# GpSimd takes rounding and subtraction steps from VectorE, and the front of a two-layer decoder is reordered

### What does this kernel compute?

```python
x = x + attn0(ln(x))    # 16 heads of 16; weights ternary: clip(round(W / mean|W|), -1, 1)
                        # input, q, k, v, softmax, y and output rounded to 127 steps
                        # of their own maximum (act_quant)
x = x + xattn0(ln(x), ctx, ctx)   # 32 query heads of 8, 8 key/value heads
x = x + moe(ln(x))      # 64 experts, top 8 by softmax over the top 8 logits, and a shared
                        # expert; silu(gate) * up, inner width 64
x = x + attn1(ln(x))    # 16 heads, causal, plain weights
x = x + xattn1(ln(x), ctx)        # latent attention: its weights fold into A (query side)
                                  # and N (output side)
x = x + ffn1(ln(x))     # weights through float8_e4m3, inner width 768, silu(gate) * up

def act_quant(x):
    scale = 127.0 / clip(max(abs(x), axis=-1), EPS)
    return clip(round(x * scale), -128, 127) / scale
```

### What was edited?

- The sums of weight magnitudes go from VectorE to ScalarE (`Abs` with an accumulator).
- The ternary weights of q, k and v are kept as two matrices (`above`, and `below` with -1), each made by one VectorE instruction straight from the raw weights, and the product runs over both, with twice the matmuls. `below` lies in the last expert staging buffer, whose first load now waits for the v product.
- GpSimd takes: the rounding of q and k; the scaling and rounding of the probabilities, now into the buffer `kq`; the last multiply of y; the subtraction of the maximum for half 1 of the cross attention, for which ScalarE copies the scores out of PSUM first; the low halves of the last network's hidden values.
- The routing row is formed from two exponentials (all logits, and the logits without the top 8) whose difference is the top 8, with its sum by an accumulator.
- The order of the calls is changed on all engines in the front, the causal and latent layers and the last network. In the front 41 filler matmuls stand where 60 stood.
- The chunks of the last network reuse four semaphores; the routing picks have one semaphore for each half.

```diff
 # GpSimd
             def dequantize_qk(u):
+                ints = E[u][:, 0:2 * D]
+                pool.wait_ge(S.a_qkmul, u + 1)
+                pool.tensor_scalar(ints, ints, MAGIC, MAGIC, ALU.add, ALU.subtract).then_inc(S.a_qkint, 1)
                 pool.wait_ge(S.a_qkint, u + 1)
...
+            def quantize_probs(u, h):
+                pool.wait_ge(S.a_exp[u], hcount(0, h))
+                pool.wait_ge(S.a_s_ps[u], hcount(0, 1))
+                pool.tensor_scalar(half(kq[u], h), half(E[u], h), 127.0, MAGIC, ALU.mult, ALU.add).then_inc(S.a_w[u], 1)
+
+            def dequantize_y(u):
+                pool.wait_ge(S.a_yint, u + 1)
+                pool.tensor_tensor(g16(qkv[u][:, 0:D], HD), g16(E[u][:, 0:D], HD), b3(T[u].b, HD), ALU.mult).then_inc(S.a_yn, 1)
+
+            def cross_sub(u, c):
+                pool.wait_ge(S.x_raw, count(c, u))
+                pool.tensor_tensor(g16(half(E[u], 1), SEQ), g16(half(E[u], 1), SEQ), b3(half(T[u].rmax, 1), SEQ), ALU.subtract).then_inc(S.x_psub, 1)
...
+            def ffn_hidden_lo(n):
+                pool.wait_ge(S.f_h_hi, n + 1)
+                if n >= FGU:
+                    pool.wait_ge(S.f_s2, n - FGU + 1)
+                pool.tensor_tensor(f_lo[n % FGU], f_h[n % FGU], f_hi[n % FGU], ALU.subtract).then_inc(S.f_h_lo, 1)
 # ScalarE
+            def magnitude(m):
+                act.wait_ge(l0_loaded[m], 16)
+                act.activation(half(PT_flat[m % 2], m // 2).rearrange("p (c n) -> p c n", c=DC), l0raw[:, m], ACT.Abs, accum_out=wmag[:, m:m + 1]).then_inc(S.mags, 1)
...
+            def cross_copy(u, c):
+                act.wait_ge(S.x_max, count(c, u))
+                copy(half(E[u], 1), half(psW[u], 1)).then_inc(S.x_raw, 1)
 # TensorE
                 for c in range(DC):
-                    last = pe.matmul(psW[u][:, lo:hi], qiT[u][:, c], tern[:, c, lo:hi], start=(c == 0), stop=(c == DC - 1))
+                    for w in (above, below):
+                        last = pe.matmul(psW[u][:, lo:hi], qiT[u][:, c], w[:, c, lo:hi], start=(c == 0 and w is above), stop=(c == DC - 1 and w is below))
 # VectorE
-                dst = ternp if m == 3 else tern[:, :, m * D:m * D + D]
                 o.mine("w")
-                o.step(("t", m), dve.tensor_scalar(dst, l0raw[:, m], wlow[:, m:m + 1], None, ALU.is_lt))
-                o.mine(("t", m))
-                dve.scalar_tensor_tensor(dst, l0raw[:, m], wup[:, m:m + 1], dst, ALU.is_gt, ALU.subtract).then_inc(S.tern_ready, 1)
+                if m < 3:
+                    dve.tensor_scalar(below[:, :, m * D:m * D + D], l0raw[:, m], wlow[:, m:m + 1], -1.0, ALU.is_lt, ALU.mult)
+                    dve.tensor_scalar(above[:, :, m * D:m * D + D], l0raw[:, m], wup[:, m:m + 1], None, ALU.is_gt).then_inc(S.tern_ready, 1)
...
-            def quantize_probs(u, h):
+            def probs_sums(u, h):
                 dve.wait_ge(S.a_exp[u], hcount(0, h))
                 o.step((u, h, "l"), dve.tensor_reduce(half(T[u].l, h), g16(half(E[u], h), SEQ), AX.X, ALU.add))
-                o.mine((u, h, "l"))
-                dve.tensor_scalar(half(E[u], h), half(E[u], h), 127.0, MAGIC, ALU.mult, ALU.add).then_inc(S.a_w[u], 1)
...
             causal_v(1)
-            add(2)
             causal_less_max(0, 0)
             causal_less_max(0, 1)
-            subtract(2)
             causal_less_max(1, 0)
             causal_less_max(1, 1)
             causal_y(0)
-            guard(2)
-            add(3)
+            add(2)
             causal_y(1)
             causal_out(0)
+            latent_in(0)
+            causal_out(1)
+            subtract(2)
+            guard(2)
```

More of the change, by code:

```diff
@@ L483, in cross_scores @@
                 if c:
[L484 to L488, removed]
+                    pe.wait_ge(S.x_pt[u], hcount(0, 1))
+                for h in range(2):
+                    for b in range(2):
+                        last = pe.matmul(psW[u][64 * b:64 * b + 64, 512 * h:512 * h + 512], opT[u][64 * h:64 * h + 64, c, 64 * b:64 * b + 64],
+                                         kx[c][u][64 * h:64 * h + 64, b], start=True, stop=True)
+                    last.then_inc(S.x_s_ps[u], 1)
             def cross_probs_T(u, c, h):
-                probs_T(u, h, S.x_sub[u], hcount(c, h), S.x_pt_ps[u])
+                if h:
+                    probs_T(u, h, S.x_psub, count(c, u), S.x_pt_ps[u])
+                else:
+                    probs_T(u, h, S.x_sub[u], c + 1, S.x_pt_ps[u])
             def cross_attend(u, c, h):
@@ L534, in _ @@
             attention_qk(1)
-            fold_g_piece(1)
             attention_v(0)
             attention_v(1)
+            fold_g_piece(0)
+            keep_warm(2, 6)
+            fold_g_piece(1)
             fold_t_piece(0)
+            keep_warm(2, 6)
+            qkT(0, 0)
+            weight_sums(3, 4, 2)
             keep_warm(6, 6)
             fold_a_piece(0)
-            qkT(0, 0)
+            qkT(1, 0)
+            keep_warm(2, 6)
+            scores(0, 0)
             fold_t_piece(1)
[L543 to L547, removed]
             fold_n_piece(0)
-            keep_warm(1, 6)
             scores(1, 0)
             fold_g_piece(2)
-            keep_warm(2, 6)
-            fold_t_piece(2)
+            attention_probs_T(0, 0)
+            fold_a_piece(1)
+            attention_probs_T(0, 1)
             fold_n_piece(1)
[L555 to L559, removed]
             attention_attend(0, 0)
             attention_attend(0, 1)
[L562 to L567, removed]
+            fold_t_piece(2)
+            fold_g_piece(3)
             attention_probs_T(1, 0)
             attention_probs_T(1, 1)
-            fold_n_piece(3)
+            fold_a_piece(2)
+            yT(0, 0)
+            fold_n_piece(2)
+            project_out(0, 0, ternp)
+            fold_t_piece(3)
+            fold_g_piece(4)
             attention_attend(1, 0)
             attention_attend(1, 1)
+            fold_a_piece(3)
+            fold_n_piece(3)
+            keep_warm(4, 6)
+            query_T(0, 0)
+            yT(1, 0)
+            cross_scores(0, 0)
+            project_out(1, 0, ternp)
             fold_t_piece(4)
@@ L575, in _ @@
             fold_a_piece(4)
-            yT(1, 0)
-            query_T(0, 0)
             fold_n_piece(4)
-            project_out(1, 0, ternp)
-            fold_g_piece(6)
             fold_t_piece(5)
[L582 to L586, removed]
             cross_probs_T(0, 0, 0)
             query_T(1, 0)
-            fold_t_piece(6)
-            cross_scores(1, 0, 0)
-            cross_scores(1, 0, 1)
             cross_probs_T(0, 0, 1)
-            cross_scores(0, 1, 0)
+            cross_scores(1, 0)
+            fold_g_piece(6)
+            cross_scores(0, 1)
             cross_attend(0, 0, 0)
-            cross_scores(0, 1, 1)
             cross_attend(0, 0, 1)
+            cross_probs_T(1, 0, 0)
+            cross_probs_T(1, 0, 1)
+            keep_warm(2, 7)
             cross_probs_T(0, 1, 0)
-            cross_probs_T(1, 0, 0)
-            fold_a_piece(6)
+            cross_scores(1, 1)
             cross_probs_T(0, 1, 1)
             cross_attend(0, 1, 0)
-            cross_scores(1, 1, 0)
+            cross_attend(1, 0, 0)
             cross_attend(0, 1, 1)
-            cross_attend(1, 0, 0)
-            cross_probs_T(1, 0, 1)
+            cross_attend(1, 0, 1)
+            cross_probs_T(1, 1, 0)
+            fold_a_piece(5)
+            cross_attend(1, 1, 0)
+            fold_t_piece(6)
+            moe_xT(0, 0)
+            cross_probs_T(1, 1, 1)
+            fold_n_piece(5)
+            logits(0)
+            cross_attend(1, 1, 1)
+            fold_g_piece(7)
+            fold_a_piece(6)
+            fold_n_piece(6)
             fold_t_piece(7)
-            cross_scores(1, 1, 1)
-            cross_attend(1, 0, 1)
+            keep_warm(1, 6)
+            moe_xT(1, 0)
             fold_a_piece(7)
[L610 to L616, removed]
+            logits(1)
             fold_n_piece(7)
[L618 to L621, removed]
             def expert_in(p):
@@ L995, in _ @@
             fold_g_copy(0)
+            cross_values(0)
             fold_g_copy(1)
+            magnitude(3)
             fold_t_copy(0)
+            qkT(0, 0)
+            cross_values(1)
             fold_a_copy(0)
[L999 to L1000 removed]
             qkT(1, 0)
[L1002 removed]
             head_values(0, 0, vbd)
             fold_n_copy(0)
+            attention_exp(0, 0)
+            fold_t_copy(1)
+            attention_exp(0, 1)
             fold_g_copy(2)
[L1006 removed]
@@ L1020, in _ @@
-            yT(0, 0)
-            fold_g_copy(4)
-            split_hi(0)
             attention_copy(1, 0)
             attention_copy(1, 1)
+            yT(0, 0)
+            fold_n_copy(2)
+            fold_a_copy(2)
+            head_values(1, 0, vbd)
+            fold_g_copy(4)
+            fold_t_copy(3)
             fold_n_copy(3)
+            split_hi(0)
+            query_T(0, 0)
```

(75 more changed lines are left out.)

254 lines of the change are left out of this document (109 added, 145 removed).

### What does the profiler show before the change?

How to read it: one execution, slowest core, us unless ns; L and a number is a source line. 1 busy time by engine, 2 the same in 40 slices (tenths; PEclk the granted TensorE clock), 3 DMA queues, 4 the chain that set the end, 5 groups by cost and what they waited for, 6 DMA issues and landing times.

```text
span 234.9 us, 4840 instructions; the slowest of 8 cores (225.9 to 234.9 us)
## 1 busy us (share of the span) xinstructions
PE 216.9 (92%) x1783; PEld 164.4 (70%) x1783; DVE 181.9 (77%) x421; ACT 122.1 (52%) x295; POOL 65.6 (28%) x86
## 2 busy tenths in 40 slices
PE   5959997999999998899999999999789898999994
PEld 2425774977766675688888888888444567887782
DVE  1799989674877788588788878888799988964385
ACT  2720085524724333578888778763439232356282
POOL 3440366000000001465344444335414012113000
PEclk9975699555799999799999999999999999999999
DMA  5999999400000679036679986100000000000001
GB/s 129 219 251 353 173 348 323 145 0 0 0 3 0 118 232 344 29 80 210 182 261 300 321 284 205 49 3 0 0 0 4 0 3 0 0 3 0 0 3 45
DMA packets 9430, 27.12 MB, mean 115 GB/s; under 512 B 1216, under 2 KB 2048, under 8 KB 8704
## 3 DMA queue, kind: packets, MB, share of 16 engines
q1 hardware_dynamic: 9120, 26.60, 38.6%
q10 hardware_dynamic: 288, 0.23, 0.4%
HBM read 26.56 MB, written 0.26 MB: 114 GB/s over the span
## 4 chain that ended last, share of the span: by engine, by line
PE 70%; DVE 17%; issue 4%; ACT 3%; DMA 3%; POOL 2%; POOLq 0%; SPq 0%; DVEq 0%; ACTq 0%
PE PS L634 19%; PE PS L660 9%; PE PS L314 6%; PE PS L357 4%; PE PS L337 4%; PE PS L348 4%; PE PS L708 3%; PE PS L323 3%; PE PS L486 3%; DMA wreg<-l0w_dram 3%; PE PS L472 2%; PE PS L452 2%; PE PS L367 2%; DVE xn L1321 2%; PE PS L716 2%
## 5 line engine op out<-in xcount | busy, mean ns | idle before, releaser
L634 PE MATMUL PS<-xT_hi,wreg 128*128 128x256 f16 x264 | 50.2, 278 | 0.0
L1280 POOL TENSOR_TENSOR hid<-hid 128x256 f16<-128x256 f32 x33 | 29.7, 899 | 36.3 <-ACT hid L845 36.3
L634 PE MATMUL PS<-xT_lo,wreg 128*128 128x256 f16 x132 | 36.7, 278 | 0.0
L1337 DVE SCALAR_TENSOR_TENSOR wreg<-stage,wreg 128x768 f16<-128x768 f32 x33 | 31.2, 951 | 0.0
L1211 POOL TENSOR_TENSOR rstds<-rstds,nhalf 128x1 f32<-128x1 f32 x12 | 8.2, 682 | 81.8 <-DVE rstds L1317 81.8
L323 PE MATMUL PS<-ones 128*128 128x512 bf16 x87 | 28.1, 449 | 2.4 <-POOL values L1206 2.4
L634 PEld LDWEIGHTS PS<-xT_hi,wreg 128*128 128x128 f16 x264 | 26.4, 100 | 3.5
L660 PE MATMUL PS<-wreg,hid 128*128 128x256 f16 x198 | 27.2, 273 | 0.9 <-POOL hid L1280 0.5
L845 ACT ACTIVATE wreg<-stage 128x768 f16<-128x768 f32 x33 | 27.5, 836 | 0.1
L845 ACT ACTIVATE hid<-hid 128x256 f16<-128x256 f32 (+1 forms) x45 | 16.9, 387 | 12.0 <-DVE hid L1634 11.4
L660 PEld LDWEIGHTS PS<-wreg,hid 128*128 128x128 f16 x198 | 19.1, 98 | 3.8 <-POOL hid L1280 1.1
(11 more groups left out here) (200 smaller groups left out, 422.8 us busy)
## 6 DMA issues: line engine op xcount, KB each, us to landing
stage<-experts_dram SPq DMA_DIRECT2D x33, 384.0 KB, 5.1
wreg<-ffn_w_dram SPq DMA_DIRECT2D x6, 384.0 KB, 5.7
wreg<-wq_dram SPq DMA_DIRECT2D x2, 1024.0 KB, 19.1
wreg<-woT_dram SPq DMA_DIRECT2D x2, 1024.0 KB, 22.5
wreg<-wkcqT_dram SPq DMA_DIRECT2D x2, 768.0 KB, 17.8
wreg<-l0w_dram SPq DMA_DIRECT2D x4, 256.0 KB, 8.5
kq<-picks_dram SPq DMA_DIRECT2D x2, 512.0 KB, 5.9
wreg<-wqrT_dram SPq DMA_DIRECT2D x2, 384.0 KB, 12.6
```

The source lines that it names most:

```text
L634: last = pe.matmul(ps_gu[s][:, TOK * h:TOK * h + TOK], w16[:, w + off:w + off + P], xT[:, c], start=(k == 0), stop=(k == 5))
L1280: pool.tensor_tensor(b_lo[p % 2], b_h[p % 2], b_hi[p % 2], ALU.subtract).then_inc(S.h_lo, 1)
L1337: dve.scalar_tensor_tensor(w16[:, w + WCOLS:w + 2 * WCOLS], stage[:, p % STAGES], WSCALE, w16[:, w:w + WCOLS], ALU.mult, ALU.subtract).the ...
```

### How long did it take before?

| what | value |
|---|---|
| time, median of 3 runs | 236.63 us |
| time of the profiled execution | 237.14 us |
| its span on the slowest core (core 3) | 234.9 us (cores: 225.9 to 234.9 us) |
| TensorE busy | 216.9 us (92%), 1783 matmuls |
| VectorE busy | 181.9 us (77%), 421 instructions |
| ScalarE busy | 122.1 us (52%), 295 instructions |
| GpSimd busy | 65.6 us (28%), 86 instructions |
| granted TensorE clock by core | 0.92 (core 3) to 0.97 |

### Faster or slower?

Run time went down by 6.5%.

The changed kernel took 220.62 us (median of 4 runs, 219.8 to 223.24) against 236.91 us of the kernel before (4 runs). The ratio is 0.9346, with a 95% interval of 0.9265 to 0.9426, so it is about 6.5% faster. The forecast was 230.5 us in a range of 225 to 237.

The account below looks back on a forecast made before the run. The prediction took TensorE as the path between 41 and 89 us, VectorE at both ends and between the layers. Gains 2 + 2 + 0.7 + 1.8 + 1 less 1.2, about 6.3 us, gave 230.5 us, range 225 to 237.

Parts of the forecast that it names:

- The step that failed: Between 41 and 89 us: TensorE works without a gap, VectorE is off the path, so taking its steps away buys little.
- the slower q,k rounding: Attention front: rounding q,k goes from 0.43 us on VectorE to about 1.08 us on GpSimd, adding 1 us.
- The start: Kernel start: first weight reduction and the normalization's second copy are both on the path; 2 us gained.
- the reduction: Start: the first weight reduction stands ahead of the first normalization, on the path, 0.69 us.
- the stretched normalization: Start: the first normalization's second copy took 2.02 us, on the path.
- The addition moved behind the causal maximum: One addition for the last layer's weights holds up the causal maximum by 1.81 us; moving it gains 1.8.
- The last network: Last layer: twelve subtractions of 0.284 us leave VectorE, 3.0 us busy in their row, of which 1 us counts.
- Fewer fillers: Front: 60 filler matmuls become 41; perhaps 2 us of that was path.
- the routing row: Router: the shorter routing row gives 0.7 us.
- The rival: Cross-attention and front: two further GpSimd hops per score group, stretched VectorE, lower clock; about 241 us; slower by over 2%: 0.13.

### Why was the prediction wrong?

The direction was right and the size was not: 230.5 us was forecast, in a range of 225 to 237, and 220.62 us was measured, 16.3 us less than before where 6.3 were expected.

**The main cause.** The attention's rounding steps on GpSimd and the new order of the calls work only together. The new order puts the transposes of tile 1's probabilities on TensorE ahead of tile 0's y, and has them rounded on GpSimd in time because they need not wait for their turn in VectorE's list. With the start's work left as in the kernel before, the steps and the order together took 223.74 us; the new order without the steps took 239.22 us, and the attention's steps without the new order 252.68 us, against 237 to 238 us of the kernel before. Those times are of the slowest core, and the clock weighs in them; on a typical core (the median over all cores and executions) it was 220.5, 231.9 and 234.9 us against 229.8 to 231.9, so the steps brought 11.4 us in the new order and cost 5.1 in the old one (there without the cross subtraction). The new order alone even lengthened the front: the earliest of its cores reached the experts at 95.1 us instead of 88.0. The new kernel with the front's steps given back to VectorE took 229.36 us, a typical core 224.8 instead of 213.9: TensorE then waited once for 3.2 us for the first rounded probabilities. With only the probabilities' rounding and the last multiply of y given back, a typical core took 221.3 us, so these account for 7.4 of the 10.9 us; there TensorE waited 2.04 us for the rounding of tile 1's probabilities, which stood behind tile 0's y in VectorE's list. Which of the two steps counts for more was not tried. The shorter start adds the rest: with it given back, a typical core took 220.5 instead of 213.9 us, and the time was 223.74 instead of 220.62 us.

**The step that failed.** The forecast said that between 41 and 89 us the path is TensorE's work and VectorE is off it, so that taking VectorE's steps away buys little there. It was read from the slowest core alone, whose TensorE ran there at a granted clock of 0.59 and 0.56, the lower of its two levels (1.2 GHz) for most of the time. At half the clock the same matmuls fill the time, and the chain shows TensorE. On core 2 of the same execution, at the full clock, VectorE was busy for 9.42 of the 10 us from 40 us on, and the chain of waits between 34 and 55 us ran mostly over VectorE. From 55 to 81 us it was TensorE's there too, so the step was wrong for the first third of its stretch, and that is where the gain lies: 11.6 us ahead of the cross scores (4.5 of them at the start), none behind them in the front. Giving the steps back cost 8.7 us of the time, where the forecast had nothing for them and even 1 us on the other side for the slower q,k rounding (the sum takes 1.2 us off where only that 1 us is worked out). That rounding was also mis-sized: about 1.08 us was assumed from a multiply of the same size, and GpSimd took 1.945 us. It was paid for by the rest.

**The clock.** The forecast took its low stretches as given, and feared lower ones with fewer fillers. In the kernel before the clock fell at 14 to 16 us, in or behind a wait of about 3 us, came back at 28 to 31 us on seven cores, and fell on four of them a second time at 42 to 43 us, just behind a wait of 1.52 us of TensorE for a ScalarE copy. On the eighth the first low stretch lasted until 41 us. Those five reached the experts at 92.3 to 96.4 us, the three others at 88.0 to 89.2. In the changed kernel the first low stretch was 3 to 7 us long and missing on one core. TensorE had no wait above 0.5 us between 40 and 80 us on any core, and one core of eight fell there all the same (at 73 us; experts at 81.7 instead of 77.5 to 79.5 us). The section "What's actually happening" of the page "TensorE: Matmul & The Clock Gate" of the Trainium skill says that the low clock is the resting state and activity releases it; the trace agrees in that the falls of the kernel before began in or behind a wait. It does not agree throughout: the fall at 73 us followed no wait longer than 0.41 us, and with the attention's steps moved in the old order the clock stayed at 0.50 from 60 to 90 us on a core whose TensorE was busy 10.00 of each 10 us. The cause of such falls stays open. But the clock is not the main cause by itself: with 14 fillers in the 3.2 us wait that the steps on VectorE leave, the clock stayed up from 30 to 42 us and tile 1's probabilities were transposed no sooner (43.26 us, and 43.37 us without the fillers, on core 0). At a mean clock of 0.984 a core of that kernel took 221.3 us, and the cores of the changed kernel at 0.984 took 213.7 to 215.3 us. In the old order it is otherwise: of the 15 us that the attention's steps cost there, most came from cores on which the clock stayed low for 20 to over 40 us, while four others reached the experts only 2 to 3 us late. Put against cores: the fastest core gained 13.5 us, the slowest 17.2, so about 3.7 us of the profiled execution's gain goes with the slow cores' higher clock (mean 0.920 before, 0.967 after on the slowest).

**The start: 2 us forecast, 4.9 us measured** at the first q,k product (20.3 to 15.4 us, medians over the cores). The forecast counted the reduction (0.69 us) and the stretched normalization (2.02 us) as pieces. What mattered more is that VectorE takes its list in order, and the reduction stood in it waiting for a weight load (1.72 us on the slowest core, 2.22 on core 2); with it on ScalarE the second tile's quantized x was ready at 10.07 us (core 0) instead of 14.70 (core 2 before). Part came back: the first two ternary steps now run beside two GpSimd expansions of 1.90 and 2.08 us and took 1.55 and 2.12 us, where the next two took 0.47, and TensorE waited 3.2 us for them. With the start's work given back, the product began 4.5 us later, a typical core took 6.6 us more and the time rose by 3.1 us.

**Two terms near what was measured.** The addition moved behind the causal maximum was put at 1.8 us, and the stretch from the last expert to the latent queries went from 26.9 us (core 2 before) to 24.8 us (core 0 after). The last network was put at 1 us, and the stretch behind the latent queries went from 39.5 to 38.8 us on the same two. Both stretches hold other calls in a new order too, so neither term is shown by itself. Fewer fillers (2 us) and the routing row (0.7 us) were not tested by themselves.

**The rival.** It said that two further GpSimd hops lengthen the cross attention, and that the clock falls lower. From the cross scores to the experts it does take 30.7 instead of 28.6 us, but not by the hops: in the new order the stretch took 30.7 us with the subtraction on GpSimd and 32.2 to 32.3 us with it on VectorE, so the hops shorten it by 1.6 us. The rest of the front's order changed as well, with other matmuls in this stretch, and which of them makes it longer was not tried. It is 2 us against a gain of 11.6 us ahead of it. The clock rose, from 0.92 to 0.97 before to 0.967 to 0.996.

### What carries over to other kernels?

Before an engine is called the limit from a full busy column, look at its granted clock, and read the chain of waits on the fastest core too: here TensorE at half its clock hid VectorE, which was the limit at the full clock. In lists worked through in order, price a move to a helper engine together with the order that it allows: on a typical core nearly the same steps cost 5 us in the old order and brought 11 us in the new one. Filling a wait with idle matmuls kept the clock up there, but it bought nothing where another engine set the path, and in the kernel tried for it the next wait took the clock down instead.

### What did the runs show of the hardware?

Two GpSimd instructions of one shape and type differed by a factor of three. Groups of GpSimd in the changed kernel (mean ns of one behind the busy time):

```profile
L1235 POOL TENSOR_SCALAR E<-E 128x512 f32<-128x512 f32 x2 | 3.9, 1945 | 5.2 <-DVE E L1471 5.2
...
L1246 POOL TENSOR_SCALAR kq<-E 128x512 f32<-128x512 f32 x4 | 2.5, 621 | 2.1 <-ACT E L863 1.9
```

The first adds and subtracts a constant in place, the second multiplies and adds into another buffer. On VectorE the kernel before took 428 ns for the first and 426 ns for the second. The page "GPSIMD Engine Reference" of the Trainium skill says of elementwise operations there, in its section "4.1 Engine selection", that "1-input is roughly line-rate". Read as VectorE's rate, the second agrees within a factor of 1.5, the first does not (4.5 times as long), and the measurement decides. The cause was not tried.

In the kernel before with 7 more fillers, cores 2 to 5 showed a clock of 0.81 from about 172 us to the end (three of them 0.50 at 178 to 184 us), while cores 0, 1, 6 and 7 stayed at 1.00 to 220 us. The section "Seeing it yourself" of the page "TensorE: Matmul & The Clock Gate" of the Trainium skill tells of a current limiter at 13/16 of the clock that takes a whole die. The level agrees (0.81), but here it held two cores of each die.
